# Attention: the first unit's queries and keys are loaded by pairs of heads, and the maxima wait for them in three parts

**Profiler page.** The page is one execution under the profiler, slowest core; times in us unless marked ns, Lnnn a source line. Parts: engine busy times, 40 slices in busy tenths (PEclk is TensorE's granted clock), DMA queues, the critical chain, the costliest instruction groups (busy, mean ns, idle before and its releaser), DMA issues. The chain is left out here.

```text
span 2880.8 us, 52910 instructions
## 1 busy us (share of the span) xinstructions
PE 2427.5 (84%) x20034; PEld 1267.4 (44%) x20035; DVE 1890.3 (66%) x2468; ACT 1703.4 (59%) x3356; POOL 433.1 (15%) x520
## 2 busy tenths in 40 slices
PE   4699999738999999999999999995740899999930
PEld 2456666412222222222222222222640799999930
DVE  6688886348999999998999999970450222222226
ACT  4477775315888888888888888884110333333310
POOL 2122232130000000000000000000017111111146
PEclk8899999858999999999999999998865899999975
DMA  2022232287040120404031030003735111111136
GB/s 88 8 74 74 66 96 72 66 231 181 6 67 9 34 39 16 60 9 64 9 53 23 16 56 13 20 6 92 207 92 206 35 36 36 36 36 36 35 108 196
DMA packets 151643, 188.04 MB, mean 65 GB/s; under 512 B 14400, under 2 KB 121920, under 8 KB 151328
## 3 DMA queue, kind: packets, MB, share of 16 engines
q1 hardware_dynamic: 138768, 149.40, 20.4%
q0 software_dynamic: 12112, 34.49, 3.5%
q10 hardware_dynamic: 576, 1.57, 0.4%
HBM read 111.61 MB, written 73.40 MB: 64 GB/s over the span
## 5 line engine op out<-in xcount | busy, mean ns | idle before, releaser
L1066 DVE TENSOR_REDUCE part_max<-ps_scores 128x2 f32<-128x1024 f32 x1024 | 1205.5, 1221 | 137.0 <-PE ps_scores L971 109.4
L1050 ACT ACTIVATE probs<-ps_scores_t 128x512 f32<-128x512 f32 x2048 | 1106.5, 596 | 196.5 <-PE ps_scores_t L988 136.1
L988 PE MATMUL ps_scores_t<-q_stack,k_stack 99*32 99x512 bf16 (+1 forms) x8192 | 638.5, 384 | 15.6 <-DMA q_stack<-neg_max_rows 7.6
L1001 PE MATMUL ps_ctx<-probs,v_tiles 128*32 128x512 f32 x4096 | 535.5, 597 | 8.3 <-ACT probs L1050 7.1
L971 PE MATMUL ps_scores<-k_stack,q_stack 64*128 64x512 bf16 x2048 | 379.8, 396 | 53.1 <-DMA q_stack<-scr_parts 32.2
L988 PEld LDWEIGHTS ps_scores_t<-q_stack,k_stack 99*32 99x32 bf16 (+1 forms) x8192 | 189.0, 96 | 474.2 <-ACT probs L1050 288.7
L1582 ACT ACTIVATE xn<-e_xt,expert_vec 128x128 f32<-128x128 f32 x142 | 57.2, 453 | 418.1 <-PE e_xt L1534 418.1
L1544 PEld LDWEIGHTS e_up<-xn 128*128 128x128 f32 x2272 | 266.7, 193 | 6.1 <-DVE xn L1617 1.4
L1544 PE MATMUL e_up<-xn 128*128 128x128 f32 x2272 | 267.2, 277 | 2.0 <-ACT xn L1582 1.0
L971 PEld LDWEIGHTS ps_scores<-k_stack,q_stack 64*128 64x128 bf16 x2048 | 95.4, 93 | 381.3 <-issue 214.8
L1556 PE MATMUL e_down<-expert_w,xn 128*128 x1136 | 256.8, 380 | 0.0
(11 more groups left out here) (201 smaller groups left out, 2150.5 us busy)
## 6 DMA issues: line engine op xcount, KB each, us to landing
expert_w<-in_W SPq DMA_DIRECT2D x16, 1024.0 KB, 14.0
scr_parts<-qk_parts SPq DMA_DIRECT2D x16, 768.0 KB, 6.6
k_stack<-scr_parts SPq DMA_DIRECT2D x90, 128.0 KB, 10.6
q_stack<-scr_parts SPq DMA_DIRECT2D x90, 128.0 KB, 10.8
scr_x_slots<-expert_zero_row SPq DMA_DIRECT2D x1, 9088.0 KB, 27.6
xn<-scr_x_slots SPq DMA_DIRECT2D x71, 128.0 KB, 2.0
scr_y_slots<-xn POOLq DMA_DIRECT2D x71, 128.0 KB, 2.9
scr_v_aug<-v_aug SPq DMA_DIRECT2D x16, 512.0 KB, 3.6
```

The lines of the kernel that those rows point to most:

```text
L988: ins = pe.matmul(psS[c:c + COLS, n % 3, :], kst[all_rows(h), par, h, kt * P + c:kt * P + c + COLS], qst[all_rows(h), par, h, QW * qc:QW * ...
L1001: ins = pe.matmul(psC[32 * h:32 * h + 32, :], vt[:, kt, 32 * h:32 * h + 32], pb[kt % 2][:, h, :], start=(kt == 0), stop=(kt == KT - 1))
L1050: act.activation(pb[kt % 2][:, h, :], psS[:, ring(w, kt, h) % 3, :], ACT.Exp, scale=DH ** -0.5).then_inc(S("ring_read"), 1)
L1066: v.tensor_reduce(pmx[:, 2 * p:2 * p + 2, a, c], psM[:, n % 2], AX.X, ALU.max).then_inc(S("max_read"), 1)
```

**Old kernel.**

| what | before |
|---|---|
| time, median of 3 runs | 2880.56 us (2878.78 to 2882.06) |
| time of the profiled execution | 2882.49 us |
| its span | 2880.8 us |
| TensorE busy (matmul) | 2427.5 us, 84% |
| VectorE busy | 1890.3 us, 66% |
| ScalarE busy | 1703.4 us, 59% |
| GpSimd busy | 433.1 us, 15% |
| maxima of the scores (line 1066, VectorE) | 1205.5 us, 1024 of 1221 ns |
| exponentials (line 1050, ScalarE) | 1106.5 us, 2048 of 596 ns |

**Reference program.**

```python
h = _layernorm(x, ln1_g, ln1_b)
q = (h @ Wq).reshape(Bb, Ss, H, Dh)
k = (h @ Wk).reshape(Bb, Ss, H, Dh)
v = (h @ Wv).reshape(Bb, Ss, H, Dh)
scores = jnp.einsum('bqhd,bkhd->bhqk', q, k) / jnp.sqrt(jnp.float32(Dh))
attn = jax.nn.softmax(scores, axis=-1)
ctx = jnp.einsum('bhqk,bkhd->bqhd', attn, v).reshape(Bb, Ss, Dd)
```

**Change tried.** Each of the two issuing engines used to issue, for the first unit, 8 LEAD loads of both of its heads over all 2048 positions (128 KB each) and then 4 REST loads; the first job waited for all 16 LEAD loads of both engines. Now each engine issues, for its head of pair 0, four keys' loads (64 KB) and four queries' loads of the first 512 positions (16 KB); the same for its head of pair 1; then four loads of the remaining 1536 queries of both heads (96 KB); then the 4 REST loads. Job 0 waits for pair 0, job 16 for pair 1, and job 32, the first of the second window, for the remaining queries. The number of loads of each engine grows from 12 to 24, the bytes stay.

```diff
+            def first_loads(eng, odd):
+
+                for p in range(2):
+                    h = 2 * p + odd
+                    for n, (k, q) in enumerate(LEAD):
+                        r = slice(64 * odd + DH * n, 64 * odd + DH * n + DH)
+                        eng.dma_start(kst[r, 0, h], src[0, 0, 0, 1, k, :, h]).then_inc(S(f"pair_loaded{p}"), 16)
+                        eng.dma_start(qst[r, 0, h, 0:QW], src[0, 0, 0, 0, q, :, h, 0:QW]).then_inc(
+                            S(f"pair_loaded{p}"), 16)
+                for n, (k, q) in enumerate(LEAD):
+                    r = slice(64 * odd + DH * n, 64 * odd + DH * n + DH)
+                    eng.dma_start(qst[r, 0, odd::2, QW:T], src[0, 0, 0, 0, q, :, odd::2, QW:T]).then_inc(
+                        S("lead_loaded"), 16)
+                load_qk(eng, 0, 0, 0, odd, REST, "rest_loaded")
...
-                load_qk(sp, 0, 0, 0, 0, LEAD, "lead_loaded")
-                load_qk(sp, 0, 0, 0, 0, REST, "rest_loaded")
+                first_loads(sp, 0)
...
-                    if n == 0:
-                        pe.wait_ge(S("lead_loaded"), 16 * 4 * len(LEAD))
+                    if n in (0, JOBS // 2):
+                        pe.wait_ge(S(f"pair_loaded{p}"), 16 * 4 * len(LEAD))
+                    elif n == JOBS:
+                        pe.wait_ge(S("lead_loaded"), 16 * 2 * len(LEAD))
                     elif j == 0 and qc == 0:
                         pe.wait_ge(S("qk_loaded"), 16 * NLOAD * (m // 4))
...
-                load_qk(act, 0, 0, 0, 1, LEAD, "lead_loaded")
-                load_qk(act, 0, 0, 0, 1, REST, "rest_loaded")
+                first_loads(act, 1)
```

**Outcome.** The kernel needs nearly the same time, 0.4% less.

| what | before | after |
|---|---|---|
| time, median of 6 runs each | 2878.49 us (2877.24 to 2882.06) | 2867.2 us (2864.1 to 2869.93) |
| profiled execution: time, span | 2882.49, 2880.8 us | 2866.94, 2865.3 us |
| first load issued to first job | 16.57 us | 6.19 us |
| first load issued to first scores | 61.41 us | 51.04 us |
| first load issued to last store of context sums | 1383.2 us | 1367.2 us |

The changed kernel takes 0.996 of the time before (95% interval 0.9947 to 0.9973): 11.3 us less by the medians, 8 to 15 us by the interval. In the profiled execution the work ahead of attention ended later (first load at 603.74 us, not 601.25), so lengths are compared from the first load on.

A forecast was written before the change was run, and what follows sets the result against it. The prediction took the first loads to bound the head of attention, with VectorE pacing the jobs after: 9.6 us gained less 0.5 for the experts' loads, about 9.1 off 2880.56, gives 2871.5 us, range 2868.8 to 2875.3.

The forecast's parts named there:

- the mechanism of the head: Head of attention: nothing computes until the loads are in; job 0 now needs 0.66 MB, so it starts earlier.
- the charge of 0.5 us for the experts' loads: First scores of attention: they come at 653 to 655, taking about 0.5 us off the gain in the likeliest case.
- the size of the head's gain: Head of attention: job 0 starts 9.6 us earlier.
- What bounds the place: Start of attention: loads hold job 0; the chain behind, maxima's DMAs 39.3 us later and scores 5.5 us after, moves whole.
- The first job's start: Head of attention: 0.66 MB takes 4.2 us at 155 GB/s, issuing 3.7 us; job 0 at about 608.2.
- Pairs and queries needed later: First jobs: pair 1 lands near 612, needed 16 jobs later, remaining queries near 618, needed 32 later; neither should stall.
- The experts' loads: DMA engines before the maxima's DMAs: 256 added packets put the backlog's end at 650 to 653.
- The second window: Attention's second window: its wait moves with the maxima's DMAs, behind zeros and the next unit's loads on the same queue.
- The strongest way to the other side: Load stream: slowed 12 us or more, scores near 667, kernel about 2885 us; slower by over 0.2% has chance 0.03.
- The range: Whole kernel: 2868.8 to 2875.3 us around 2871.5; chance of faster by over 0.2% is 0.86.

**Why the prediction was partly wrong.**

What happened: the change took the kernel from 2878.49 to 2867.2 us, 11.3 us less (ratio 0.996, 0.9947 to 0.9973). The prediction gave 2871.5 us, 9.1 us off the 2880.56 of before, with 2868.8 to 2875.3 as its range. The direction and the mechanism of the head held; the time fell 1.6 us below the range. Two steps failed: the charge of 0.5 us for the experts' loads, which measured 0, and the size of the head's gain, 9.6 us against 9.8 to 10.4 measured.

The main cause of the measured outcome: at the head of attention every engine but GpSimd stood still until 2.1 MB of queries and keys had landed, 16.6 us after the first load was issued (16.4 us in a second trace). Now the first product of queries and keys needs 0.66 MB of it and starts after 6.2 us (6.6 us in a second trace). That is 9.8 to 10.4 us, and nothing behind it gives them back: from that product to the last store of context sums it took 1366.7 and 1364.0 us before, 1361.0 and 1362.5 us after. With the new loads but one wait for all of them, the first product came after 13.86 us and the kernel took 2877.34 us, 2.9 us under the 2880.28 of before: the split of the wait carries the larger part of the head, 7.2 to 7.7 us, the pieces and their order 2.6 to 2.7 us. Loads by pairs of heads, but with all 2048 queries of a head at once, saved 7.7 to 7.8 us of the head and 9.7 us of the time. The first 512 queries ahead of the others, but both pairs of heads together, saved 4.9 to 5.0 us and 3.7 us.

Point by point:

- *What bounds the place.* The prediction said that nothing computes until the loads are in and that the rest of attention's start hangs on the first job (the first product of queries and keys) as a whole. Right: from the first job to the DMAs that bring the first row maxima it took 39.30 us before and 39.31 after, from there to the first scores 5.54 us in both.
- *The first job's start.* Predicted 4.2 us of bytes at 155 GB/s and 2 to 3 us of latency: 6.95 us after the first load. Measured 6.19 and 6.63: the head's gain was sized at 9.6 us and came to 9.8 to 10.4. The term that was mis-sized is the one of the bytes. In the 3.7 us from 2.5 us after the first load on, the changed kernel moved 177 and 181 GB/s in its two traces with the DMA engines 0.64 and 0.61 busy, where the kernel before moved 148 and 153 with all of them busy. The one-head loads of 64 and 16 KB landed 2.1 to 3.3 us after their issue (2.2 to 4.4 in the second trace) and hardly queued up. So the eight issues of a queue set the start: the last one came at 3.3 us, and 2.9 us later (3.4 in the second trace) the first job ran. This is read from the timelines; no run changed the number of issues at equal bytes. Where the queries' loads stayed at 64 KB the loads did queue up, landing up to 8.6 us after their issue, and the sum by bytes came near again (8.73 us against 9.3, for 1.05 MB).
- *Pairs and queries needed later.* No stall was expected where the second pair of heads is first used, 16 jobs on, nor where the remaining queries are, 32 jobs on, and there was none: the first 32 reductions ran in 36.30 us without a gap, and the remaining queries had landed 13.8 us after the first load at the latest (15.0 in a second trace), some 30 us before their use.
- *The experts' loads* (the loads of the experts' weights on SyncE's queue, ahead of the DMAs that bring the first row maxima). This step was wrong in sign. The prediction had the 256 added packets push the end of these loads to 650 to 653 us, into the way of the maxima's DMAs, and took 0.5 us off the gain; no row gave a price of a packet. In fact these loads came sooner: the first of 1 MB was issued 18.7 and 20.9 us after the first load in two traces, in place of 22.7 and 22.2, and they ended after about 43.7 and 45.8 us, in place of 47.5 and 47.0. In the first trace the DMA engines had been idle for 1.8 us when the maxima's DMAs were issued; in the second they fell idle just then. The first scores followed these DMAs by 5.54 us in both, so that term is zero.
- *The second window.* The scores of the next 512 queries, which wait for their maxima behind zeros and loads on the same queue, were to move with the rest, and did: they start 9.6 to 11.2 us sooner after the first load, and their wait for the DMA queue was 7.20 and 6.79 us in two traces before, 6.23 and 7.29 in two after.
- *The strongest way to the other side*, the whole stream of loads slowed by 12 us, did not come: the experts' loads ended some 1 to 4 us sooner.
- *The range.* The time came out 4.3 us under the 2871.5 predicted. 2.1 us of it is the kernel before, whose median went from 2880.56 us over three runs to 2878.49 over six; as a gain, the 11.3 us lie inside the 5.3 to 11.8 that the range allows, near its end. The other 2.2 us are gain. The two steps that failed make 0.7 to 1.3 us of them. The rest, 0.9 to 1.5 us, is not shown to belong to the change. Six runs of it spread over 5.8 us, five further ones had a median of 2869.09 us, inside the range, and a stage whose code is the same in all kernels, from the last context store to the first scatter of tokens, took 170.05 and 167.04 us in two traces of the kernel before and 166.78 and 171.38 in two of the changed one. On the lower side the range left 2.7 us, less than this scatter; on which side of its end the median fell was in part luck.

The two profiled spans differ by 15.5 us, which is more than the change. 2.3 us of it is one window in the first trace of before, which took 44.18 us there and 41.85 in a second trace of the same kernel. In the two second traces, attention from the first load to the last store of context sums took 1380.45 us before and 1369.13 after, 11.3 us less, as the medians have it.

**What to carry to other kernels.**

Where engines stand still for the first loads, ask which bytes the first step reads, load those first and give them a semaphore of their own; a smaller piece is worth little if the wait still asks for all of it (2.9 us against 11.2 here). Size such a head twice, by bytes and by the number of issues on a queue, and take the larger: here, with 80 KB for each two issues of a queue the issues set it, with 128 KB the bytes did. Before reading a few microseconds from two spans, look at a stage whose code did not change: its spread is what one trace can't resolve.

**What the runs showed of the hardware that was not expected.**

The same 2.1 MB into the same partitions landed at different speeds by how they were cut: 16.57 and 16.42 us in 16 loads of two heads, about 15.5 us in 32 loads of one head (an estimate: last issue at 609.8, up to 8.6 us to landing, first issue at 602.94), and 13.86 us in the change's pieces. In the changed kernel the last group, 96 KB loads of the remaining queries of two heads, landed in 2.7 to 4.8 us; whole ones of 128 KB in the kernel before in up to 17.8 us, behind a queue:

```profile
L911 ACTq DMA_DIRECT2D q_stack<-scr_parts x6: 442/445/446, 601.7 to 606.4; - x6
...
DMA to landing us min/median/max: 4.8/11.5/17.8
```

(kernel before, ScalarE's queries of two heads, and the landings of both queues). In the kernel after, the first 512 queries of one head, 16 KB:

```profile
L921 ACTq DMA_DIRECT2D q_stack<-scr_parts x8: 437/442/449, 604.2 to 610.8; - x8
...
DMA to landing us min/median/max: 2.2/2.6/3.3
```

Loads of one head also moved faster than loads of two with the DMA engines busy throughout. From 2.5 to 8.5 us after the first load the kernel before moved 159 and 157 GB/s in its two traces, the kernel with the first 512 queries ahead (128 and 32 KB loads of two heads) 155, and the kernel with 64 KB loads of one head 174, all at a DMA share of 1.03 to 1.09. The windows from 609 to 617 us of the last kernel, and then of the one with the first queries ahead, show the same order beside the 155 of the kernel before:

```profile
609.00:617.00 8.00, 2.86 (x10) 0.47 (x10) 4.61 (x5) 0.00 (x0) 7.96 (x3) 0.50 1.06 169
...
609.00:617.00 8.00, 2.25 (x8) 0.37 (x8) 3.37 (x3) 0.00 (x0) 7.96 (x3) 0.50 1.07 161
```

Why the cut by heads moves the same rows faster was not tried and stays open. The experts' loads, which write all 128 partitions, moved far more in the kernel before:

```profile
625.00:640.00 15.00, 7.91 (x26) 1.36 (x26) 15.00 (x14) 0.00 (x0) 0.00 (x0) 0.50 1.04 416
```

That agrees with the Trainium skill, "SBUF — State Buffer", section "Door 1: The DMA port swizzle", by which bandwidth depends on how many of the 16 ports the partitions reach, and 16 partitions reach four. The experts' loads are also larger, 1 MB against 16 to 128 KB, and no run here separates the two. The same section of the Trainium skill has 104 GB/s for 1 MiB on partitions 0 to 15. The Trainium skill, "SBUF — State Buffer", section "Can I just issue two DMAs to hit both halves?", puts two concurrent DMAs, at partition 0 and at 64, only 6% above one. The loads here are smaller, two queues issue them, and several are under way at once on different sixteens of partitions, so this is not the trial of that section of the Trainium skill. They moved 155 to 174 GB/s with the DMA engines busy, 1.5 to 1.7 times the 104 of the section named first; for such loads the measurement decides.
